# The product of values and exponentials in the tensor-product loop, moved from VectorE to GpSimd

## The chip, the cores and the metric

The kernel runs on one core of one Trainium2 chip. The metric is the device time of that core in microseconds. The program is written by hand in blocks: each engine (PE is TensorE, DVE is VectorE, ACT is ScalarE, POOL is GpSimd, SP is SyncE) has its own list of instructions and runs it in order, and the engines meet only at semaphores.

## The reference

Two graph layers run over 3125 nodes and 103125 edges (50000 in both directions and a loop for each node), sorted by target. The first is an attention layer with 4 heads of 16. The second is the one that the change touches. For each edge it computes keys and values as a tensor product of the gathered node row, 9 spherical harmonics and per-edge weights, then a softmax over the edges of a node:

```python
acc = sh[:, 0:1] * (x_e @ C[:, 0, :])
for s in range(1, S):                      # S = 9
    acc = acc + sh[:, s:s + 1] * (x_e @ C[:, s, :])
return acc * w                             # k and v: [E, 8 heads, 16]
...
attn = jnp.einsum('ehd,ehd->eh', q[edge_src], k)
amax = jax.ops.segment_max(attn, edge_src, num_segments=n)
ex = jnp.exp(attn - amax[edge_src])
denom = jax.ops.segment_sum(ex, edge_src, num_segments=n)
upd = jax.ops.segment_sum(v * alpha[..., None], edge_src, num_segments=n)
```

The division by the sum of exponentials is done after the sum over edges, so inside the loop each value is only multiplied by the exponential of its head, `v * ex`. This product is the subject.

## The kernel before, in words

The edges are cut into 202 tiles of 512, each as 4 groups (Q) of 128 edges on the 128 partitions. After a preparation stage (up to 160 us) the first layer's loop runs to about 1255 us, then a stage between the layers, then the tensor-product loop from about 1385 to 3300 us, and a last stage that joins the partial sums of tiles.

The tensor-product loop is a software pipeline. In turn i each engine does a fixed list of steps, each for a tile some turns ahead or behind; the number beside a step's name in the lists is that offset. `pipelined` writes such a list as a hardware loop whose body has 4 turns (RING); `unrolled` writes out all turns, which GpSimd uses. The order within an engine is therefore the order of the list, and nothing reorders it.

The steps that matter, with their lines in the kernel before:

- GpSimd: `times_q` (L1523) multiplies the keys of a tile, kvs, by the spread queries, q_of, into kq. Then `gather_x` issues four indirect DMAs (L1513) that fetch the 512 node rows of the tile five turns ahead; each reads its 128 row numbers from the tile src_i in SBUF.
- VectorE, in this order in a turn: the second half of the weighting of keys and values (`product(1)`, L1751, bank times win), `subtract` (L1779), two outer products with a bank (L1712), `logits` (L1760, the sum of kq over each head), `weigh` (L1784, the values times the exponentials, into va), then `lo(0)` (L1730, z minus its rounded part), `outer` (L1703), `lo(1)` (L1730), `lo_last` (L1740), `outer_last` (L1720), two scans for the segment maximum (L1766, L1772) and `product(0)` (L1751), which stands beside the `product(1)` of the next turn.
- ScalarE: among copies, `weights` (L1671) writes the exponentials into the last 8 columns of each group of va.
- TensorE: 56 matmuls a turn of the tensor product (L1573), and transposes and sums; `sums` (L1601) adds va over the edges of a node, one turn after it is ready. `turn_max` (L1592) waits for the scans, `turn_x` (L1549) for `outer_last`.
- SyncE issues the loads and stores.

The tile va has two buffers, kvs four, kq one. `weigh` for tile i-2 stands in the same turn as `times_q` and `logits` for tile i-1.

Of the kernel before, what the change touches and what calls it, by code (L numbers as in the profile page):

```python
# [29 lines left out]
H0, DH = 4, 16  # L30
H1 = 8
O1 = H1 * DH
# [20 lines left out]
def need(eng, sem, n):  # L53

    if not isinstance(n, int) or n > 0:
        eng.wait_ge(sem, n)


def pipelined(eng, stages, depth=2):

    most, least = max(a for _, a in stages), min(a for _, a in stages)

    def step(it, i, b):
        for f, a in stages:
            if not isinstance(i, int) or 0 <= i + a < NST:
                f(it + (b + a) // depth, i + a, (b + a) % depth)

    first = max(1, -(-(depth - least) // depth))
    end = (NST - 1 - max(most, 0)) // depth
    for i in range(-max(most, 0), depth * first):
        step(i // depth, i, i % depth)
    with eng.Fori(first, end) as it:
        for b in range(depth):
            step(it, it * depth + b, b)
    for i in range(depth * end, NST - least):
        step(i // depth, i, i % depth)


def unrolled(stages, depth=2):

    most, least = max(a for _, a in stages), min(a for _, a in stages)
    for i in range(-most, NST - least):
        for f, a in stages:
            if 0 <= i + a < NST:
                f((i + a) // depth, i + a, (i + a) % depth)
# [25 lines left out]
def bcast(ap, axis, n):  # L114

    ap = ap.unsqueeze(axis)
    shape = list(ap.shape)
    shape[axis] = n
    return ap.broadcast_to(shape)


def gnn(nc, x, src, dst, ea64, ea9, Wq0, bq0, Wk0, bk0, Wv0, bv0, Wo0, bo0, Wf0, bf0, g0, be0,
# [3 lines left out]
    def sb(name, shape, dt=F32, where=None):  # L126
        return (where or ctx).enter_context(nc.sbuf_tensor(name, shape, dt))

    def sem(name):
        return ctx.enter_context(nc.semaphore(name))  # L130
# [4 lines left out]
    with ctx:  # L135
# [60 lines left out]
        RING = 4  # L196
# [25 lines left out]
        with ph:  # L222
# [78 lines left out]
            with nc.Block() as block:  # L301
                @block.sync
                def _(sp):

                    sp.dma_start(dst_flat[0:E].unsqueeze(0), dst.unsqueeze(0)).then_inc(lin, 16)
                    sp.dma_start(src_flat[0:E].unsqueeze(0), src.unsqueeze(0)).then_inc(lin, 16)
                    for a, b in even(0, NP):
                        sp.dma_start(xs[a:b, :, :], x.rearrange("(p j) d -> p j d", j=NJ)[a:b]).then_inc(x_in, 16)
                    sp.wait_ge(near_in, 32)
                    for k in range(6):  # L310
                        need(sp, filled[k % 4], 16 * (k // 4))
                        sp.dma_start(*fills[k]).then_inc(filled[k % 4], 16)
# [452 lines left out]
        with ph:  # L765
            RING = 4
# [16 lines left out]
            def edge_sem(name):  # L783
                edge_sems.append(nc.alloc_semaphore(name=name))
                return edge_sems[-1]
# [13 lines left out]
            score_ready, exp_done, feat_ready = edge_sem("score_ready"), edge_sem("exp_done"), edge_sem("feat_ready")  # L799
# [597 lines left out]
        with ph:  # L1397
            RING = 4
# [13 lines left out]
            va = [sb(f"va{b}", [P, Q, O1 + H1], F32, ph) for b in range(2)]  # L1412
# [7 lines left out]
            kvs = [sb(f"kvs{b}", [P, Q, 2 * O1], F32, ph) for b in range(RING)]  # L1420
# [10 lines left out]
            below_ready, exp_done, max_copied = sem("below_ready"), sem("exp1_done"), sem("max_copied")  # L1431
            va_ready, sum_mm, rows_cp = sem("va_ready"), sem("sum1_mm"), sem("rowt_cp")
# [13 lines left out]
            with nc.Block() as block:  # L1446
# [57 lines left out]
                @block.gpsimd  # L1504
                def _(pool):
                    def gather_x(it, i, b):

                        if i < RING:
                            return

                        need(pool, x_mm, i - RING + 1)
                        for q in range(Q):
                            pool.indirect_dma_start(  # L1513
                                xg[b][:, q, :], None, h1_tab,
                                bass.IndirectOffsetOnAxis(ap=src_i[:, i * Q + q:i * Q + q + 1], axis=0))\
                                .then_inc(x_got[b], 16)

                    def times_q(it, i, b):
                        pool.wait_ge(kv_ready, i * 2 + 2)
                        pool.wait_ge(q_taken, i + 1)  # L1520

                        need(pool, attn_ready, i)
                        pool.tensor_tensor(kq[:, :].rearrange("p (q o) -> p q o", q=Q), kvs[b][:, :, 0:O1],  # L1523
                                           q_of[b % 2][:, :].rearrange("p (q o) -> p q o", q=Q), ALU.mult)\
                            .then_inc(kq_ready, 1)

                    unrolled([(times_q, -1), (gather_x, 5)], RING)

                @block.tensor
                def _(pe):  # L1530
# [156 lines left out]
                def _(dve):  # L1687
# [35 lines left out]
                    def lo(k):  # L1723

                        def stage(it, i, b):
                            dve.wait_ge(hi_out, i * 3 + k + 1)

                            need(dve, a_mm, i * 2 - 2)
                            c = slice(2 * k, 2 * k + 2)
                            dve.tensor_tensor(z_lo[b % 2][:, c, :], z[b % 2][:, c, :], z_hi[b % 2][:, c, :].bitcast(F32),  # L1730
                                              ALU.subtract).then_inc(lo_out, 1)
                        return stage
# [12 lines left out]
                    def product(half):  # L1745
                        def stage(it, i, b):
                            if half == 0:
                                need(dve, kq_ready, i - RING + 1)
                                dve.wait_ge(w_in[b % 2], 16 * (2 * it + b // 2 + 1))
                            dve.wait_ge(a_mm, i * 2 + half + 1)  # L1750
                            dve.tensor_tensor(kvs[b][:, 2 * half:2 * half + 2, :], wsb[b % 2][:, 2 * half:2 * half + 2, :],  # L1751
                                              bank[6 + half][:, :].rearrange("p (q o) -> p q o", q=2), ALU.mult)\
                               .then_inc(kv_ready, 1)
                        return stage
# [24 lines left out]
                        dve.tensor_tensor(below[b % 2][:, :], attn[b % 2][:, :], bank[SHARED][:, 0:Q * H1], ALU.subtract)\  # L1779
                           .then_inc(below_ready, 1)  # L1780

                    def weigh(it, i, b):
                        dve.wait_ge(exp_done, i + 1)
                        dve.tensor_tensor(va[b % 2][:, :, 0:O1].rearrange("p q (h d) -> p q h d", d=DH),  # L1784
                                          kvs[b][:, :, O1:2 * O1].rearrange("p q (h d) -> p q h d", d=DH),
                                          bcast(va[b % 2][:, :, O1:O1 + H1], 3, DH), ALU.mult).then_inc(va_ready, 1)

                    pipelined(dve, [(product(1), -1), (subtract, -2), (outer_spread, 2), (logits, -1), (weigh, -2), (lo(0), 1),
                                    (outer, 2), (lo(1), 1), (lo_last, 1), (outer_last, 3), (segment_max, -1),
                                    (product(0), 0)], RING)  # L1790

# [215 lines left out]
```

## Time and profile before

| | us |
|---|---|
| median of 3 runs (lowest, highest) | 3428.14 (3427.87, 3428.89) |
| the profiled execution, its own time | 3427.73 |
| its span | 3426.0 |
| busy in the span: PE, DVE, ACT, POOL | 3082.6, 2736.1, 1975.9, 2385.2 |
| granted TensorE clock, mean | 0.941 of full |
| L1784, DVE, 202 products of values and exponentials | 682 ns each |
| L1523, POOL, 202 products of keys and queries | 261.8, 1296 ns each |
| L1513, POOL, 792 gathers | 1133.0, 1431 ns each |

A busy time is the sum over an engine's instructions, not the share that it sets of the end. Instructions of VectorE overlap by some tens of ns, so the spacing of starts is shorter than the mean duration. In a row, "idle before" is the time in which the engine stood still ahead of these instructions, and what ended it.

### The profile page before, as it was taken

How to read it: one execution, taken by the hardware profiler on the slowest of the kernel's cores; microseconds unless marked ns; L12 is line 12 of the kernel's file. 1: busy time of each engine (PE TensorE's matmuls, PEld its weight loads, DVE VectorE, ACT ScalarE, POOL GpSimd, SP SyncE). 2: the span in 40 equal slices, each digit the busy share in tenths (PEclk: the TensorE clock that was granted, in tenths of full speed). 3: DMA queues.
4: the chain of work that ended last, by engine and by line, in shares of the span. 5: the costliest groups of instructions: out<-in, count | busy, mean ns of one | idle time of the engine just before them, and what ended most of it. 6: DMA issues, size and time to landing. Idle time of an engine off the chain costs nothing. (4 is left out here: it accounts for less than half of the span.)

```text
span 3426.0 us, 84186 instructions
## 1 busy us (share of the span) xinstructions
PE 3082.6 (90%) x23119; PEld 2878.2 (84%) x23119; DVE 2736.1 (80%) x4974; ACT 1975.9 (58%) x4762; POOL 2385.2 (70%) x1997
## 2 busy tenths in 40 slices
PE   2099999999999943899999999999999999999964
PEld 1088888888888842799999999999999999999953
DVE  5366666666666643899999999999999999999953
ACT  1033333333333331788888888888888888888830
POOL 3577777777777755577777777777777777777630
PEclk9599999999999965899999999999999999999975
DMA  7599999999999962777777777777777777777721
GB/s 297 164 272 279 281 277 281 277 281 278 281 279 281 275 204 70 194 215 213 214 215 216 215 216 216 216 217 213 214 215 216 215 216 216 216 216 214 219 83 36
DMA packets 807557, 763.44 MB, mean 223 GB/s; under 512 B 399265, under 2 KB 668032, under 8 KB 806734
## 3 DMA queue, kind: packets, MB, share of 16 engines
q1 hardware_dynamic: 630826, 641.34, 62.0%
q0 software_dynamic: 56640, 87.65, 11.9%
q10 hardware_dynamic: 120030, 33.79, 4.5%
q8 instruction: 21, 0.34, 0.0%
q14 instruction: 40, 0.32, 0.0%
HBM read 471.62 MB, written 291.76 MB: 223 GB/s over the span
## 5 line engine op out<-in xcount | busy, mean ns | idle before, releaser
L1513 POOL DMA_INDIRECT xg<-h_tab,src_i x792 | 1133.0, 1431 | 220.5 <-issue 192.0
L809 POOL DMA_INDIRECT kv<-kv_tab,src_i x808 | 799.4, 989 | 246.1 <-issue 245.2
L1573 PE MATMUL bank<-C_hi,z_hi 128*128 128x256 f32 x4040 | 657.5, 293 | 0.1
L1573 PE MATMUL bank<-C_lo,z_hi 128*128 128x256 f32 x4040 | 603.8, 279 | 0.0
L1573 PEld LDWEIGHTS bank<-C_hi,z_hi 128*128 128x128 f32 x4040 | 530.6, 189 | 1.1 <-issue 0.3
L1573 PEld LDWEIGHTS bank<-C_lo,z_hi 128*128 128x128 f32 x4040 | 530.6, 188 | 0.0
L933 DVE TENSOR_TENSOR wsb<-bank,b 128x512 f32<-128x512 f32 x404 | 279.4, 691 | 297.4 <-PE bank L997 297.3
L1573 PE MATMUL bank<-C_hi,z_lo 128*128 128x256 f32 x3232 | 510.4, 280 | 0.0
L1625 ACT ACTIVATE z_hi<-z 128x1024 fp32r<-128x1024 f32 x404 | 426.5, 1056 | 142.1 <-PE bank L1573 137.8
L1730 DVE TENSOR_TENSOR z_lo<-z,z_hi 128x1024 fp32r<-128x1024 f32 x404 | 492.5, 1219 | 4.0 <-ACT z_hi L1625 3.9
L1523 POOL TENSOR_TENSOR kq<-kvs,q_of 128x512 f32<-128x512 f32 x202 | 261.8, 1296 | 310.8 <-DVE kvs L1751 310.8
L997 PE MATMUL bank<-W,hid 128*128 128x256 f32 x1616 | 446.6, 399 | 3.0 <-DVE wsb L933 2.0
L1573 PEld LDWEIGHTS bank<-C_hi,z_lo 128*128 128x128 f32 x3232 | 435.6, 188 | 0.0
L997 PEld LDWEIGHTS bank<-W,hid 128*128 128x128 f32 x1616 | 274.9, 190 | 93.4 <-DVE wsb L933 64.9
L1616 ACT ACTIVATE xT<-bank 64x256 f32<-64x256 f32 x808 | 306.3, 379 | 57.9 <-PE bank L1549 48.6
L867 ACT ACTIVATE hid<-bank,b 128x512 f32<-128x512 f32 x202 | 138.8, 687 | 331.0 <-PE bank L987 331.0
L1642 ACT ACTIVATE same<-drow,dst_e 128x128 f32<-128x128 int16 x808 | 259.0, 391 | 5.1
L1712 DVE TENSOR_TENSOR z<-bank,xT 128x512 f32<-128x512 f32 x404 | 256.5, 671 | 0.0
L1751 DVE TENSOR_TENSOR kvs<-win,bank 128x512 f32<-128x512 f32 x404 | 252.0, 659 | 1.9 <-PE bank L1573 1.9
L1703 DVE TENSOR_TENSOR z<-xT,sh 128x1024 f32<-128x1024 f32 x202 | 246.3, 1219 | 3.4 <-DMA sh<-sh_tab 3.4
L1601 PE MATMUL bank<-va,same 128*128 128x136 f32 x1616 | 229.6, 285 | 0.9 <-ACT rowt L1679 0.9
L957 PEld LDWEIGHTS bank<-feat,same 128*128 128x128 f32 x1616 | 212.0, 192 | 10.4
(259 smaller groups left out, 5203.6 us busy)
## 6 DMA issues: line engine op xcount, KB each, us to landing
w_tab<-wsb SPq DMA_DIRECT2D x202, 512.0 KB, 3.5
sh<-sh_tab SPq DMA_DIRECT2D x404, 256.0 KB
win<-w_tab SPq DMA_DIRECT2D x202, 512.0 KB, 4.7
sum_edge<-rowt SPq DMA_DIRECT2D x202, 288.0 KB, 3.7
q_edge<-zq SPq DMA_DIRECT2D x202, 256.0 KB
qs<-q_edge SPq DMA_DIRECT2D x202, 256.0 KB
sum_edge<-rows ACTq DMA_DIRECT2D x202, 136.0 KB
qs<-q_edge SPq DMA_DIRECT2D x202, 128.0 KB
```

The lines of the kernel that those rows point to most:

```text
L809: pool.indirect_dma_start(kv[b][:, q, :], None, kv0_tab, bass.IndirectOffsetOnAxis(ap=src_i[:, i * Q + q:i * Q + q + 1], axis=0))\
L933: dve.tensor_tensor(wsb[b][:, 2 * half:2 * half + 2, :], bank[6][:, :].rearrange("p (q o) -> p q o", q=2), bcast(b2[:, :], 1, 2), ALU.add) ...
L997: ins = nc.tensor.matmul(bank[6][:, r * 2 * O1:(r + 1) * 2 * O1], hid[b % 2][:, 2 * half + r, :], W2[:, :], start=True, stop=True)
L1513: pool.indirect_dma_start(xg[b][:, q, :], None, h1_tab, bass.IndirectOffsetOnAxis(ap=src_i[:, i * Q + q:i * Q + q + 1], axis=0))\
L1523: pool.tensor_tensor(kq[:, :].rearrange("p (q o) -> p q o", q=Q), kvs[b][:, :, 0:O1], q_of[b % 2][:, :].rearrange("p (q o) -> p q o", q=Q) ...
L1573: ins = nc.tensor.matmul(bank[6 + q // 2][:, (q % 2) * 2 * O1:(q % 2 + 1) * 2 * O1], zt[b % 2][:, c, e], ct[:, c, :], start=(n == 0), stop ...
L1616: ins = nc.scalar.activation(of_half(xT[b % 2][f, :], r), bank[0][g, 0:2 * P].rearrange("p (h e) -> p h e", e=P), ACT.Copy)
L1625: nc.scalar.activation(z_hi[b % 2][:, 2 * k:2 * k + 2, :], z[b % 2][:, 2 * k:2 * k + 2, :], ACT.Copy).then_inc(hi_out, 1)
L1642: ins = nc.scalar.activation(same[b][:, q, :], drow[b % 2][:, q * P:(q + 1) * P], ACT.Square, bias=dst_e[:, bass.ds(i * Q + q, 1)], scale= ...
L1712: dve.tensor_tensor(z[b % 2][:, 2 + c, :], bank[SH_BANK + c][:, :], xT[b % 2][:, :], ALU.mult)\
L1730: dve.tensor_tensor(z_lo[b % 2][:, c, :], z[b % 2][:, c, :], z_hi[b % 2][:, c, :].bitcast(F32), ALU.subtract).then_inc(lo_out, 1)
L1751: dve.tensor_tensor(kvs[b][:, 2 * half:2 * half + 2, :], wsb[b % 2][:, 2 * half:2 * half + 2, :], bank[6 + half][:, :].rearrange("p (q o) ...
```

## The change

VectorE's step `weigh` is taken out of its list and put into GpSimd's, between `times_q` and `gather_x`, for the same tile (offset -2) and with the same operands and the same wait for the exponentials. As GpSimd now reads the values in kvs, VectorE waits, ahead of writing kvs[b], for the product of four tiles before (`va_ready`).

```diff
@@ -1524,7 +1524,13 @@
                                            q_of[b % 2][:, :].rearrange("p (q o) -> p q o", q=Q), ALU.mult)\
                             .then_inc(kq_ready, 1)
 
-                    unrolled([(times_q, -1), (gather_x, 5)], RING)
+                    def weigh(it, i, b):
+                        pool.wait_ge(exp_done, i + 1)
+                        pool.tensor_tensor(va[b % 2][:, :, 0:O1].rearrange("p q (h d) -> p q h d", d=DH),
+                                           kvs[b][:, :, O1:2 * O1].rearrange("p q (h d) -> p q h d", d=DH),
+                                           bcast(va[b % 2][:, :, O1:O1 + H1], 3, DH), ALU.mult).then_inc(va_ready, 1)
+
+                    unrolled([(times_q, -1), (weigh, -2), (gather_x, 5)], RING)
 
                 @block.tensor
                 def _(pe):
@@ -1746,6 +1752,7 @@
                         def stage(it, i, b):
                             if half == 0:
                                 need(dve, kq_ready, i - RING + 1)
+                                need(dve, va_ready, i - RING + 1)
                                 dve.wait_ge(w_in[b % 2], 16 * (2 * it + b // 2 + 1))
                             dve.wait_ge(a_mm, i * 2 + half + 1)
                             dve.tensor_tensor(kvs[b][:, 2 * half:2 * half + 2, :], wsb[b % 2][:, 2 * half:2 * half + 2, :],
@@ -1779,13 +1786,7 @@
                         dve.tensor_tensor(below[b % 2][:, :], attn[b % 2][:, :], bank[SHARED][:, 0:Q * H1], ALU.subtract)\
                            .then_inc(below_ready, 1)
 
-                    def weigh(it, i, b):
-                        dve.wait_ge(exp_done, i + 1)
-                        dve.tensor_tensor(va[b % 2][:, :, 0:O1].rearrange("p q (h d) -> p q h d", d=DH),
-                                          kvs[b][:, :, O1:2 * O1].rearrange("p q (h d) -> p q h d", d=DH),
-                                          bcast(va[b % 2][:, :, O1:O1 + H1], 3, DH), ALU.mult).then_inc(va_ready, 1)
-
-                    pipelined(dve, [(product(1), -1), (subtract, -2), (outer_spread, 2), (logits, -1), (weigh, -2), (lo(0), 1),
+                    pipelined(dve, [(product(1), -1), (subtract, -2), (outer_spread, 2), (logits, -1), (lo(0), 1),
                                     (outer, 2), (lo(1), 1), (lo_last, 1), (outer_last, 3), (segment_max, -1),
                                     (product(0), 0)], RING)
 
```

In the built program the lines after L1526 move by 6 or 7. GpSimd's list in the middle of the loop; kq is the product with the queries, va the weighted values, xg a gather's buffer (four gathers in a row). Before:

```order
L1523 TENSOR_TENSOR kq<-kvs0,q_of0 128x512
L1513 DMA xg2<-h1_tab,src_i 128x64 x4
L1523 TENSOR_TENSOR kq<-kvs1,q_of1 128x512
L1513 DMA xg3<-h1_tab,src_i 128x64 x4
L1523 TENSOR_TENSOR kq<-kvs2,q_of0 128x512
```

Now:

```order
L1523 TENSOR_TENSOR kq<-kvs0,q_of0 128x512
L1529 TENSOR_TENSOR va1<-kvs3,va1 128x4x128
L1513 DMA xg2<-h1_tab,src_i 128x64 x4
L1523 TENSOR_TENSOR kq<-kvs1,q_of1 128x512
L1529 TENSOR_TENSOR va0<-kvs0,va0 128x4x128
L1513 DMA xg3<-h1_tab,src_i 128x64 x4
```

The product of va stands behind each kq and ahead of the four gathers of the turn.

VectorE's list over the same place; z_lo, z_hi and z are the parts of the outer product, attn the logits. Before:

```order
L1712 TENSOR_TENSOR z<-bank,xT 128x512 x2
L1760 TENSOR_REDUCE attn<-kq 128x32
L1784 TENSOR_TENSOR va<-kvs,va 128x4x128
L1730 TENSOR_TENSOR z_lo<-z,z_hi 128x1024
L1703 TENSOR_TENSOR z<-xT,sh 128x1024
```

Now (L1718, L1767, L1736 and L1709 are the former L1712, L1760, L1730 and L1703):

```order
L1718 TENSOR_TENSOR z<-bank,xT 128x512 x2
L1767 TENSOR_REDUCE attn<-kq 128x32
L1736 TENSOR_TENSOR z_lo<-z,z_hi 128x1024
L1709 TENSOR_TENSOR z<-xT,sh 128x1024
```

The subtraction into z_lo now follows the reduction directly. The lists of TensorE, ScalarE and SyncE are the same in both.

## Rows read from the trace of the kernel before

**Rows 1.** Windows: stretch, its length, busy us by engine, granted clock, DMA share, GB/s.
```profile
1500.00:3300.00 1800.00, 1793.58 (x14857) 1745.90 (x14855) 1737.91 (x2852) 1471.35 (x3414) 1313.96 (x933) 1.00 0.76 213
```
**Rows 2.** One line, 2200 to 2800 us: count, ns min/median/max, first and last start.
```profile
L1523 POOL TENSOR_TENSOR kq<-kvs,q_of x64: 1288/1297/1305, 2200.0 to 2792.6; 128x512 f32<-128x512 f32 x64
```
**Rows 3.** Timeline of VectorE, one turn: start us, us, instruction, idle before.
```profile
2415.02 1.25 DVE L1751 TENSOR_TENSOR kvs<-win,bank 128x512 f32<-128x512 f32 x2
2416.19 0.17 DVE L1779 TENSOR_TENSOR below<-attn,bank 128x32 f32<-128x32 f32 x1
2416.29 1.27 DVE L1712 TENSOR_TENSOR z<-bank,xT 128x512 f32<-128x512 f32 x2
2417.68 0.69 DVE L1760 TENSOR_REDUCE attn<-kq 128x32 f32<-128x512 f32 x1
2418.28 0.68 DVE L1784 TENSOR_TENSOR va<-kvs,va 128x512 f32<-128x512 f32 x1
2418.88 1.22 DVE L1730 TENSOR_TENSOR z_lo<-z,z_hi 128x1024 fp32r<-128x1024 f32 x1
2420.01 1.22 DVE L1703 TENSOR_TENSOR z<-xT,sh 128x1024 f32<-128x1024 f32 x1
2421.15 1.22 DVE L1730 TENSOR_TENSOR z_lo<-z,z_hi 128x1024 fp32r<-128x1024 f32 x1
...
2424.06 0.41 DVE L1772 TENSOR_TENSOR_SCAN seg_max<-mask,upto_max 32x128 f32<-32x128 bf16 x1
2424.41 1.25 DVE L1751 TENSOR_TENSOR kvs<-win,bank 128x512 f32<-128x512 f32 x2
```
**Rows 4.** Timeline of GpSimd over the same turn.
```profile
2416.35 1.30 POOL L1523 TENSOR_TENSOR kq<-kvs,q_of 128x512 f32<-128x512 f32 x1 [1.29 <-DVE kvs L1751]
2417.79 0.98 POOL L1513 DMA_INDIRECT xg<-h_tab,src_i  x1
2419.08 1.83 POOL L1513 DMA_INDIRECT xg<-h_tab,src_i  x1 [0.30 <-issue]
2421.22 1.96 POOL L1513 DMA_INDIRECT xg<-h_tab,src_i  x1 [0.30 <-issue]
2423.49 0.94 POOL L1513 DMA_INDIRECT xg<-h_tab,src_i  x1 [0.31 <-issue]
2425.73 1.30 POOL L1523 TENSOR_TENSOR kq<-kvs,q_of 128x512 f32<-128x512 f32 x1 [1.30 <-DVE kvs L1751]
```
**Rows 5.** Waits from 1500 to 3300 us: total us, times, longest us.
```profile
POOL kq L1523 <- DVE kvs L1751: 279.4, 191, 8.2
...
DVE attn L1760 <- POOL kq L1523: 13.1, 49, 1.3
```
**Rows 6.** Groups, TensorE weight loads, 1500 to 3300: busy us, mean ns | idle before.
```profile
L1549 PEld LDWEIGHTS bank<-ident,xg 128*128 128x128 f32 x374 | 52.0, 139 | 24.9
L1592 PEld LDWEIGHTS bank<-ident,seg_max 128*128 128x128 f32 x192 | 26.7, 139 | 21.1 <-DVE seg_max L1772 2.8
```
**Rows 7.** Timelines of VectorE and GpSimd in the first layer's loop.
```profile
603.13 0.41 DVE L923 TENSOR_TENSOR feat<-kv,feat 128x256 f32<-128x256 f32 x1
...
603.25 1.12 POOL L809 DMA_INDIRECT kv<-kv_tab,src_i  x1 [0.30 <-issue]
```
**Rows 8.** Timeline of GpSimd in the preparation stage.
```profile
6.46 0.28 POOL L348 TENSOR_SCALAR_AFFINE_SELECT ident<-ident 128x128 f32<-128x128 f32 x1 [0.24 <-POOL qn L346]
6.71 0.28 POOL L351 TENSOR_SCALAR_AFFINE_SELECT row_l<-row_l 128x128 f32<-128x128 f32 x1
```
**Rows 9.** Timeline of ScalarE in the same turn: the exponentials of va.
```profile
2416.54 0.22 ACT L1671 ACTIVATE va<-below 128x32 f32<-128x32 f32 x1
```
**Rows 10.** Timeline of GpSimd between the layers: a fill behind a gather.
```profile
1270.56 0.95 POOL L1053 DMA_INDIRECT own<-sum_edge,last_i  x1 [0.30 <-issue]
1271.50 2.78 POOL L1120 MEMSET sh_rows<- 128x3200 f32 x1
```

## Prediction, made before the change was run

> **What bounds the kernel now.** I read the split of the span into windows first, because the share of busy time on the page mixes stages. From 1500 to 3300 us, which is the loop that the change touches, TensorE is busy for 1793.58 of 1800 us at full clock, VectorE for 1737.91 and GpSimd for 1313.96 [rows 1]. Two engines look full and GpSimd seems to have a quarter of its time free. That does not say which of the two sets the pace, so I followed one turn in the order of time.
>
> The product kq of GpSimd starts 64 times between 2200.0 and 2792.6 us [rows 2]: 592.6 / 63 = 9.406 us a turn. The loop makes 202 of them, so 201 intervals hold 1890.6 us of the span of 3426.0.
>
> In the turn that begins with the products of L1751, VectorE ends the second of them at 2415.02 + 1.25 = 2416.27 [rows 3] and GpSimd starts kq at 2416.35 [rows 4]. kq takes 1.30 and ends at 2417.65; the reduction L1760, which reads it, starts at 2417.68, so 0.03 later. From there VectorE starts the next instruction every 0.60 (L1784 at 2418.28, L1730 at 2418.88), and from L1730 it runs without a pause for the profile to name until the next pair L1751 ends at 2424.41 + 1.25 = 2425.66; kq follows at 2425.73 [rows 3, 4]. The ring closes: 1.30 (kq) + 0.03 + 0.60 (L1760) + 0.60 (L1784) + 6.85 (L1730 to the next kq) = 9.38 us. So the pace is set by a ring that passes through VectorE and GpSimd, and every fourth turn L1760 comes 0.1 later, with its wait for kq listed 49 times [rows 5], which makes the mean 9.406.
>
> TensorE is close behind and not in front: its weight loads wait ahead of L1549 for 24.9 us and ahead of L1592 for 21.1 us over some 190 turns [rows 6], 0.24 us a turn together. Part of that is hidden under running matmuls. I take half, 0.12, so TensorE alone could turn in about 9.28 us; its bound lies between 9.16 and 9.40. This is the most that any relief of VectorE can bring: about 0.12 x 201 = 24 us.
>
> GpSimd's turn: after kq 0.14, gathers of 0.98, 1.83, 1.96 and 0.94 with 0.30 between them, ending at 2424.43, and then 1.30 us of waiting for L1751 [rows 4]. The wait is 279.4 us in all [rows 5]. The added instruction must fit into these 1.30 us.
>
> **A resource that the totals don't show.** The four gathers do the same work, yet two take twice as long. The one at 2419.08 lies on L1730 (2418.88 to 2420.10), the one at 2421.22 on the second L1730 (2421.15 to 2422.37); the short ones start under L1760 and under L1720 or the scans [rows 3, 4]. L1730 reads two tiles of SBUF; L1712 and L1751 read one of them from a bank. If a gather needs 0.94 and the rest is waiting, it was let go at 2419.97 and 2422.24, both 0.13 before L1730's end. In the first layer's loop the same happens in small: the gather at 603.25 takes 1.12, beside L923 (two SBUF inputs, 603.13 to 603.54), so it was let go at 603.43, 0.11 before that end [rows 7]. So an operation of VectorE with two SBUF inputs keeps GpSimd from reading while it runs. Whether GpSimd holds up VectorE in the same way can't be seen: kq now lies only under L1779, L1712 and the start of L1760, none of which has two SBUF inputs [rows 3, 4]. That is the open question.
>
> The Trainium skill, "SBUF — State Buffer", section "Who interferes with whom", says that a VectorE instruction with two SBUF inputs and a GpSimd instruction that reads SBUF exclude each other, and that whoever issues first keeps the other fully out. The trace agrees with it in the one direction that it shows.
>
> **The change part by part.** Removed from VectorE: 202 L1784 of 0.68, each worth 0.60 from start to start. Added on GpSimd: 202 products of the same 128x512, between kq and the four gathers.
>
> - Its length w. The nearest row is kq, 1.288 to 1.305 us for the same number of elements with two SBUF inputs [rows 2]. The new one reads kvs in rows of 128 and repeats each exponential 16 times. On VectorE such reading costs nothing visible (0.68, against 1.27 for the pair L1712 of the same size) [rows 3], so I take 1.30. It can't be less than kq; the patterns might make it longer, and I keep 1.60 as the far end.
> - Its start d after kq. Two selections of GpSimd that follow each other start 0.25 apart with 0.28 of length each, so -0.03 [rows 8]; a gather starts 0.14 after kq [rows 4]. I take 0.03. Its wait costs nothing: the exponentials of that tile end at 2416.54 + 0.22 = 2416.76 [rows 9], 0.9 before kq ends.
> - What VectorE gains. With L1784 gone, L1730 could start 0.60 after L1760, at 2418.28. The new product would by then run from 2417.68 to 2418.98. If GpSimd keeps VectorE out in the way the rows show for the reverse, L1730 starts at 2418.98 + e. e is -0.12 if it is let go as early as the gathers are, and I allow +0.12 as the mirror of it; I take -0.05. So L1730 starts no earlier than before (2418.88): the 0.60 gained is spent waiting. The ring is then 1.30 (kq) + d + 1.30 (new product) + e + 6.85 = 9.45 + d + e = 9.43.
> - What GpSimd must still do. Count from the start S of the first L1730. The first gather lies on it and ends at S + 1.09 + 0.94 = S + 2.03; the second starts at S + 2.33, lies on the second L1730 (S + 2.27) and ends at S + 4.30, as the third does now; the others end at S + 5.55 and S + 6.83. The next kq can start x after that, while the ring above wants it at S + 6.85. For x a fill starts directly behind a gather (1270.56 + 0.95 to 1271.50), and a gather 0.30 behind a gather [rows 10, 4]. I take 0.10, nearer to the fill, as kq is no gather. So GpSimd's own turn is 2.60 + d + e + 6.83 + 0.10 = 9.51, and this is the longer ring: all of the slack of 1.30 is used and 0.1 more.
> - The late start of L1760 in every fourth turn now lies beside the new product and costs nothing.
> - VectorE's new wait in front of L1751 is for a product of four tiles before, done some three turns (28 us) earlier, and costs nothing while the instruction handling hides behind the scans in front of it (0.41 of L1772). Behind it stand L1751 and so kq; uncovered it would cost its handling on each turn, which no row shows by itself, and I bound it by the 0.1 us of the fourth turns.
> - The sums of TensorE, L1601, read the result six us later and stay covered. SyncE, ScalarE and TensorE keep their instructions.
>
> Sum: 9.51 - 9.406 = 0.10 a turn, x 201 = 21 us. The last tile's product adds 0.6. The profiled execution took 3427.73, with 1.7 around its span, and lies 0.4 below the median of the runs, 3428.14. So I predict 3449 us. About 7 us, 0.2%, is what a measurement can tell from nothing.
>
> One figure of the skill speaks for more: the same page ("A bandwidth-pool intuition that's wrong") puts the restart of a blocked GpSimd DMA at about 115 ns after the end of VectorE's operation, where the rows here have it about 0.13 us before. With e = +0.115 the sum would be 9.68 and the time 3482.
>
> **Bounds.** With d -0.03, e -0.12, x 0: 9.30 a turn, 3407 us. With d 0.14, e 0.12, x 0.30: 9.99 a turn, 3545 us. Several such ends at once are unlikely.
>
> **Rivals.**
> - Faster: GpSimd doesn't hold VectorE up. Then L1730 starts at 2418.28, VectorE's ring is 9.38 - 0.60 = 8.78, and GpSimd, whose first gather then finds L1730 nearly done and takes about 1.15, comes to about 8.7. TensorE sets 9.28, giving 3404 us. For it: no row shows VectorE held, and the first gather starts its read under L1760 with no visible effect on L1784. Against: both would read through whatever kept the gathers waiting for 0.9 and 1.0 us, and the gather's own read is too short to prove anything.
> - Same: the hold is there, but d and e are at their low ends and x is near zero, so that the turn is 9.37 to 9.44. It gives 3421 to 3435. Rows 8 speak for it, the 0.14 and 0.30 around gathers against.
> - Much slower: the product with repeated exponentials takes 1.60 rather than 1.30. It decides as soon as it goes beyond 1.2, because the slack is gone by then; then each 0.1 us costs 20 us. At 1.60 the turn is 9.81 and the time 3510. If instead VectorE shuts out the product in the middle of its run, for the 1.0 us of L1730, the end is similar: 8.7 + 1.0 = 9.7, 3487 us.
> - The change doesn't do what it says: that the product would wait for its exponentials and hold the gathers back. The 0.9 us of rows 9 excludes this.
>
> **How the numbers follow.** Forecast, 3436 to 3480: 0.46. Faster rival: 0.23. Same: 0.18. Much slower: 0.13. So faster 0.24 (a little of the low end), same 0.17, slower 0.59. The range reaches from the TensorE floor to just under the product of 1.60: 3402 to 3498. The forecast's own range is 3436 to 3480.
>
> **What would show it.** Right: the wait of kq for L1751 shrinks from 1.30 to near nothing, an idle time or a longer L1730 appears on VectorE behind L1760, the first gather takes about 1.9, and the turn is 9.5 with TensorE idle for 0.2. Wrong: L1730 starts 0.60 after L1760 at its usual 1.22, or the new product takes much over 1.3, or gathers that start under L1730 take 0.94.

## The result

The changed kernel takes 3405.04 us (median of 3 runs, 3403.82 to 3406.14) against 3428.14: ratio 0.9932, 95% interval 0.9912 to 0.9951. It is faster by 23 us. The time lies inside the range that was given, but the forecast was slower, 3449, and that direction was wrong. The time is that of the rival called "faster", 3404 us, though not by that rival's mechanism, as the runs below show.

The profiled execution of the changed kernel has a span of 3403.3 us, 22.7 less than before. The line numbers are those of the changed file: L1736 is the former L1730, L1709 the former L1703, L1758 the former L1751, L1767 the former L1760, L1598 and L1555 the former L1592 and L1549. First the windows view of the stretch of [rows 1], in the same columns:

```profile
1500.00:3300.00 1800.00, 1779.66 (x14893) 1750.45 (x14892) 1694.57 (x2671) 1483.86 (x3424) 1317.80 (x1141) 0.99 0.75 214
```

The loop now ends ahead of 3300, so the last part of the stretch is no loop and lowers the busy times. The pace is read better from the starts of kq and of the moved product (the view of one line, as [rows 2]: lengths in ns, minimum, median, maximum, then first and last start):

```profile
L1523 POOL TENSOR_TENSOR kq<-kvs,q_of x65: 1284/1293/1302, 2201.9 to 2796.7; 128x512 f32<-128x512 f32 x65
...
L1529 POOL TENSOR_TENSOR va<-kvs,va x65: 1052/1062/1077, 2203.2 to 2798.0; 128x512 f32<-128x512 f32 x65
```

(2796.7 - 2201.9) / 64 = 9.294 us a turn, 0.112 less than the 9.406 of [rows 2]. Times 201 turns that is 22.5 us: the loop accounts for nearly all of the difference of 22.7. The second line holds the first surprise: the product on GpSimd takes 1.06 us, less than kq.

One turn of VectorE, as [rows 3]:

```profile
2406.34 1.27 DVE L1718 TENSOR_TENSOR z<-bank,xT 128x512 f32<-128x512 f32 x2
2407.72 0.69 DVE L1767 TENSOR_REDUCE attn<-kq 128x32 f32<-128x512 f32 x1
2408.32 1.47 DVE L1736 TENSOR_TENSOR z_lo<-z,z_hi 128x1024 fp32r<-128x1024 f32 x1
2409.72 1.21 DVE L1709 TENSOR_TENSOR z<-xT,sh 128x1024 f32<-128x1024 f32 x1
2411.08 1.23 DVE L1736 TENSOR_TENSOR z_lo<-z,z_hi 128x1024 fp32r<-128x1024 f32 x1
```

And of GpSimd, as [rows 4]:

```profile
2406.39 1.30 POOL L1523 TENSOR_TENSOR kq<-kvs,q_of 128x512 f32<-128x512 f32 x1 [1.30 <-DVE kvs L1758]
2407.64 1.07 POOL L1529 TENSOR_TENSOR va<-kvs,va 128x512 f32<-128x512 f32 x1
2408.85 1.81 POOL L1513 DMA_INDIRECT xg<-h_tab,src_i  x1
2410.96 0.95 POOL L1513 DMA_INDIRECT xg<-h_tab,src_i  x1 [0.30 <-issue]
2412.21 0.95 POOL L1513 DMA_INDIRECT xg<-h_tab,src_i  x1 [0.30 <-issue]
2413.46 0.94 POOL L1513 DMA_INDIRECT xg<-h_tab,src_i  x1 [0.30 <-issue]
2415.66 1.29 POOL L1523 TENSOR_TENSOR kq<-kvs,q_of 128x512 f32<-128x512 f32 x1 [1.26 <-DVE kvs L1758]
```

Three things are to be seen. The first L1736 takes 1.47 instead of 1.22. If the extra 0.25 us is waiting, it read from 2408.57 on, 0.14 before the product's end at 2408.71. Only one gather is long now (1.81), where two were. The second starts at 2410.96, 0.12 ahead of the second L1736 (2411.08), and takes 0.95. That L1736 is late: it starts 0.15 us behind the end of L1709, where before the second L1730 started 0.08 ahead of the end of L1703 [rows 3]; the waits below show what it waits for. With the old spacing it would have started at 2410.85, ahead of the gather. And GpSimd still waits 1.26 us for its next kq: it has taken up a product of 1.06 and lost nothing of its slack, because a gather that used to wait 1.0 us no longer does.

The waits of the same stretch, as [rows 5], and TensorE's weight loads, as [rows 6]:

```profile
POOL kq L1523 <- DVE kvs L1758: 271.8, 191, 7.0
...
ACT q_of L1663 <- PE bank L1566: 85.4, 190, 1.8
...
DVE z_lo L1736 <- ACT z_hi L1631: 28.6, 154, 0.9
```

```profile
L1555 PEld LDWEIGHTS bank<-ident,xg 128*128 128x128 f32 x374 | 51.7, 138 | 25.1
L1598 PEld LDWEIGHTS bank<-ident,seg_max 128*128 128x128 f32 x192 | 26.8, 140 | 1.2 <-DVE seg_max L1779 1.1
```

The idle time ahead of L1598 has gone from 21.1 to 1.2 us; that ahead of L1555 is as it was (25.1), so I take it to belong to how the loads follow each other. ScalarE now waits for TensorE on every turn (L1663: 190 times, 85.4 us; before, at L1657, 3 times, 5.0 us), and VectorE waits for ScalarE (154 times, 28.6 us; before, at L1730, once, 0.5 us). The chain of waits runs out from TensorE.

A stretch that lies wholly inside the loop shows the same. In the windows view the first two busy times are TensorE's matmuls and its weight loads, then VectorE, ScalarE and GpSimd. Before, then after:

```profile
1500.00:3200.00 1700.00, 1700.00 (x14100) 1655.61 (x14099) 1654.94 (x2714) 1404.40 (x3255) 1273.63 (x905) 1.00 0.77 215
...
1500.00:3200.00 1700.00, 1700.00 (x14271) 1675.16 (x14270) 1627.02 (x2563) 1428.24 (x3295) 1270.95 (x1098) 1.00 0.76 218
```

TensorE is drawn as busy throughout in both, at full clock, so its busy time tells nothing; but in the same 1700 us it now does 14271 matmuls instead of 14100, 1.2% more, as the turn is 1.2% shorter.

### The profile page after: what moved, and what is told of

Same layout as the page of the kernel before. It is cut to its first block and busy times, and to the rows that moved or that the text cites. A ratio compares the mean times of both kernels' runs of the same rounds, so it can differ in the third digit from the quotient of the medians.

```text
span 3403.3 us, 84290 instructions
## 1 busy us (share of the span) xinstructions
PE 3059.4 (90%) x23119; PEld 2877.7 (85%) x23119; DVE 2682.0 (79%) x4772; ACT 1982.0 (58%) x4762; POOL 2379.3 (70%) x2199
## 5 line engine op out<-in xcount | busy, mean ns | idle before, releaser
L1513 POOL DMA_INDIRECT xg<-h_tab,src_i x792 | 919.5, 1161 | 220.3 <-issue 188.9
L1736 DVE TENSOR_TENSOR z_lo<-z,z_hi 128x1024 fp32r<-128x1024 f32 x404 | 538.6, 1333 | 37.8 <-ACT z_hi L1631 32.4
L1718 DVE TENSOR_TENSOR z<-bank,xT 128x512 f32<-128x512 f32 x404 | 257.2, 674 | 1.5
L1758 DVE TENSOR_TENSOR kvs<-win,bank 128x512 f32<-128x512 f32 x404 | 252.0, 659 | 2.1 <-PE bank L1579 2.1
L1709 DVE TENSOR_TENSOR z<-xT,sh 128x1024 f32<-128x1024 f32 x202 | 245.8, 1217 | 3.9 <-DMA sh<-sh_tab 3.9
L1607 PE MATMUL bank<-va,same 128*128 128x136 f32 x1616 | 222.6, 281 | 0.9 <-ACT rowt L1685 0.9
```

Source lines behind the costliest of these rows:

```text
L1513: pool.indirect_dma_start(xg[b][:, q, :], None, h1_tab, bass.IndirectOffsetOnAxis(ap=src_i[:, i * Q + q:i * Q + q + 1], axis=0))\
L1718: dve.tensor_tensor(z[b % 2][:, 2 + c, :], bank[SH_BANK + c][:, :], xT[b % 2][:, :], ALU.mult)\
```

## The experiments

Theory A, formed on this trace: before, the ring through VectorE and GpSimd set the turn of 9.38 us; after, TensorE sets it at 9.29. GpSimd's product does keep VectorE's L1736 out, but it costs less than L1784 did. The ring is then 1.30 (kq) - 0.05 + 1.06 - 0.14 + 6.85 = 9.02 us, hidden under TensorE. Rivals: the ring still sets the turn and has only got shorter; or VectorE is not kept out at all. Each ratio is to runs of the kernel before made beside the run, with medians of 3426.84, 3427.29 and 3427.57 us. The expectations call the lines by their numbers in the kernel before.

**No product at all.** The step leaves GpSimd's list, VectorE's new wait goes with it, `sums` waits for the exponentials instead, and the value columns of va are filled once:

```diff
-                    unrolled([(times_q, -1), (weigh, -2), (gather_x, 5)], RING)
+                    for k in range(2):
+                        pool.memset(va[k][:, :, 0:O1], 1.0).then_inc(va_ready, 1)
+                    unrolled([(times_q, -1), (gather_x, 5)], RING)
```

> The changed kernel without any product of values and exponentials: the value columns of va are set to 1 once, so the sums are of ones (this part of the computation is left out). Theory A (TensorE sets the turn of 9.29 us after the change, the product costs nothing any more): 3404 us, within 4 of the changed kernel's 3405, and the first L1730 of a turn back at 1.22 us. Rival B (the changed kernel's turn is still set by the ring of VectorE and GpSimd, which has become shorter than 9.38 by 0.1): without the product that ring falls to 8.8 us and the time falls by more than 10 us below 3405, as far as TensorE lets it.

Measured: 3403.92 us (3402.61 to 3404.38), ratio 0.9932 (0.9915 to 0.9948). The changed kernel has the same ratio. So the product costs nothing there any more, and 3404 is what the rest of the kernel takes. VectorE in this run, grouped by line from 1500 to 3300 us (busy, mean ns | idle before):

```profile
L1734 DVE TENSOR_TENSOR z_lo<-z,z_hi 128x1024 fp32r<-128x1024 f32 x378 | 461.7, 1221 | 76.6 <-ACT z_hi L1629 76.5
```

The same line of the changed kernel:

```profile
L1736 DVE TENSOR_TENSOR z_lo<-z,z_hi 128x1024 fp32r<-128x1024 f32 x379 | 506.0, 1335 | 33.6 <-ACT z_hi L1631 28.6
```

Without the product the mean is back at 1221 ns, and the 44 us that it is shorter in sum appear as more waiting for ScalarE. Relief of VectorE is passed on as idle time. The windows view of this run:

```profile
1500.00:3200.00 1700.00, 1700.00 (x14270) 1675.16 (x14269) 1585.69 (x2561) 1428.06 (x3293) 1040.37 (x915) 1.00 0.76 218
```

VectorE is busy for 41 us less than in the changed kernel and GpSimd for 231 less, while TensorE's weight loads take the same 1675.16 us and their number differs by one. That is the strongest sign that TensorE sets the turn; no run changed TensorE's own work to show it directly.

**A spare reduction in the ring, before and after.** VectorE reduces a constant 128x128 tile behind the reduction of kq, in both kernels:

```diff
+                    def spare(it, i, b):
+                        dve.tensor_reduce(spare_t[:, :], ident[:, :].rearrange("p (g d) -> p g d", d=DH), AX.X, ALU.add)
...
-(logits, -1), 
+(logits, -1), (spare, 0), 
```

> The kernel before with one spare reduction (128x128 to 128x8, nobody reads it) on VectorE behind L1760, inside the ring of VectorE and GpSimd. Theory A (before, this ring set the turn of 9.38 us): start to start it takes about 0.20 us, all of it is added to each turn, + 40 us, 3468. Rival B (TensorE already set the turn before, and the change gained by something else): no more than + 10 us.

> The changed kernel with the same spare reduction at the same place. Theory A (TensorE sets the turn, the ring has 0.26 us to spare, and L1730 is held back there anyway by GpSimd's product): no change, 3405 within 4 us; the first L1730 of a turn gets shorter by as much as it starts later (1.46 to about 1.26). Rival B (the ring still sets the turn): + 20 to + 40 us.

Measured: before with it 3471.83 us, ratio 1.0128 (1.0111 to 1.0144), so + 44.5; after with it 3404.19 us, 0.9933 (0.9916 to 0.9949), so nothing. The starts of kq in the first:

```profile
L1524 POOL TENSOR_TENSOR kq<-kvs,q_of x63: 1287/1296/1306, 2202.2 to 2799.2; 128x512 f32<-128x512 f32 x63
```

(2799.2 - 2202.2) / 62 = 9.629, 0.22 a turn more. VectorE in the first:

```profile
2406.41 0.27 DVE L1758 TENSOR_REDUCE spare_t<-ident 128x8 f32<-128x128 f32 x1
2406.60 0.68 DVE L1788 TENSOR_TENSOR va<-kvs,va 128x512 f32<-128x512 f32 x1
```

and in the second:

```profile
2407.30 0.28 DVE L1765 TENSOR_REDUCE spare_t<-ident 128x8 f32<-128x128 f32 x1
2407.50 1.27 DVE L1737 TENSOR_TENSOR z_lo<-z,z_hi 128x1024 fp32r<-128x1024 f32 x1
```

The same instruction costs its full spacing (0.19 here) where the ring sets the turn and nothing where TensorE does. In the second, the subtraction starts 0.20 later, counted from the reduction of kq, and is 0.20 shorter (1.27 against 1.47): it was waiting for GpSimd's reads all the same. This shows that a ring through VectorE set the pace before and does not after. That the ring passes through kq as well is read from the starts: L1760 starts 0.03 us behind kq's end [rows 3, 4], and with the spare product behind the gathers (below), where VectorE waits 1.08 us for kq, its counterpart starts 0.04 behind it.

**The product twice.** Once into a spare tile, then into va:

```diff
+                        pool.tensor_tensor(again[:, :, :].rearrange("p q (h d) -> p q h d", d=DH),
+                                           kvs[b][:, :, O1:2 * O1].rearrange("p q (h d) -> p q h d", d=DH),
+                                           bcast(va[b % 2][:, :, O1:O1 + H1], 3, DH), ALU.mult).then_inc(va_ready, 1)
                         pool.tensor_tensor(va[b % 2][:, :, 0:O1].rearrange("p q (h d) -> p q h d", d=DH),
```

> The changed kernel with the product done twice on GpSimd, once into a spare tile, once into va. Theory A (GpSimd's product keeps VectorE's L1730 out until its reads are done): ring = 1.30 + 3 x about 1.0 of overlap-corrected products, that is 1.30 - 0.05 + 1.06 - 0.05 + 1.06 - 0.14 + 6.85 = 10.03 us a turn, 3553 us; the first L1730 of a turn measures 1.22 + 1.2 = 2.4 to 2.5 us. Rival B (L1730's extra 0.24 us in the changed kernel has another cause and VectorE isn't kept out): GpSimd's own turn is 8.0 + 1.0 = 9.0 us, below TensorE's 9.29, so 3405 us, and L1730 stays at 1.46.

Measured: 3553.88 us, ratio 1.0368 (1.0351 to 1.0386). Theory A's 3553 is met (its "3 x" should read two products, as its sum has); the rival's 3405 is out. Timelines of VectorE and of GpSimd in one turn:

```profile
2406.33 0.69 DVE L1772 TENSOR_REDUCE attn<-kq 128x32 f32<-128x512 f32 x1 [0.21 <-POOL kq L1524]
2406.94 2.48 DVE L1741 TENSOR_TENSOR z_lo<-z,z_hi 128x1024 fp32r<-128x1024 f32 x1
...
2406.25 1.07 POOL L1531 TENSOR_TENSOR again<-kvs,va 128x512 f32<-128x512 f32 x1
2407.26 1.06 POOL L1534 TENSOR_TENSOR va<-kvs,va 128x512 f32<-128x512 f32 x1
```

L1741 took 2.48: 1.22 of its own from 2408.20 on, 0.12 before the second product ends at 2408.32. In the turn ahead of it the second product lost the race:

```profile
2396.98 1.38 DVE L1741 TENSOR_TENSOR z_lo<-z,z_hi 128x1024 fp32r<-128x1024 f32 x1
2398.28 2.08 DVE L1714 TENSOR_TENSOR z<-xT,sh 128x1024 f32<-128x1024 f32 x1
...
2396.22 1.05 POOL L1531 TENSOR_TENSOR again<-kvs,va 128x512 f32<-128x512 f32 x1
2397.24 2.04 POOL L1534 TENSOR_TENSOR va<-kvs,va 128x512 f32<-128x512 f32 x1
```

There VectorE slipped in between the two, the product waited a full 1.0 for it, and the next VectorE operation then waited for the product (2.08). Either order costs about the same: from one first L1741 to the next it is 9.96 us in this turn and 10.05 in the one above, up to 2416.99. So theory A's sum, which knew only one order, met the time partly by luck. The two turns agree with the Trainium skill, "SBUF — State Buffer", section "Who interferes with whom": whoever is first keeps the other fully out. The rows ahead of the change could show it in one direction only; here both stand. A run further down does not follow it by the recorded starts.

**A dense second operand.** Ones in a 128x512 tile in place of the repeated exponentials:

```diff
-                                           bcast(va[b % 2][:, :, O1:O1 + H1], 3, DH), ALU.mult).then_inc(va_ready, 1)
+                                           flat[:, :, :].rearrange("p q (h d) -> p q h d", d=DH), ALU.mult).then_inc(va_ready, 1)
```

> The product on GpSimd takes a dense 128x512 tile of ones as its second input instead of the exponentials repeated 16 times (the weighting is left out, the values pass unchanged). Theory A (the product is shorter than kq, 1.06 against 1.29, because of the repeated operand): its length becomes 1.27 to 1.31 us, L1730 is held 0.2 longer (1.68), the ring is 9.26 and the time stays at 3405 to 3410. Rival B (it is shorter because it stands directly behind kq, or because of where its output lies): it stays at 1.06.

Measured: 3404.26 us, ratio 0.993 (0.9911 to 0.995; one further execution took 8423.5 us, which nothing here explains). Timelines of VectorE and GpSimd:

```profile
2406.26 1.69 DVE L1740 TENSOR_TENSOR z_lo<-z,z_hi 128x1024 fp32r<-128x1024 f32 x1
...
2409.01 1.23 DVE L1740 TENSOR_TENSOR z_lo<-z,z_hi 128x1024 fp32r<-128x1024 f32 x1
...
2405.57 1.29 POOL L1532 TENSOR_TENSOR va<-kvs,flat 128x512 f32<-128x512 f32 x1
2407.01 1.80 POOL L1514 DMA_INDIRECT xg<-h_tab,src_i  x1
2409.12 1.94 POOL L1514 DMA_INDIRECT xg<-h_tab,src_i  x1 [0.30 <-issue]
```

The length is 1.29, as kq's, so the repeated operand is what made it 1.06. L1740 grows from 1.47 to 1.69, by nearly the same. The second gather is held again (1.94): the second L1740 now starts 0.11 ahead of it. GpSimd has almost no wait left. Still the time is the same: even a product as long as the prediction took fits under TensorE's 9.29, though only just.

**A spare product behind the gathers, in two kinds.** In one run GpSimd multiplies a constant tile by itself behind the four gathers, in the other by a second constant tile:

```diff
+                    def spare(it, i, b):
+                        pool.wait_ge(va_ready, min(i + 2, NST) + i)
+                        pool.tensor_tensor(again[:, :, :], flat[:, :, :], flat[:, :, :], ALU.mult).then_inc(va_ready, 1)
...
+                    unrolled([(times_q, -1), (weigh, -2), (gather_x, 5), (spare, -3)], RING)
```

> The changed kernel with a spare product of two constant dense tiles (128x512) on GpSimd behind the four gathers of the turn. It shows x, the time from the end of a gather to the start of a product, which the prediction put at 0.10 us between 0.00 and 0.30; I expect 0.0 to 0.15. GpSimd then needs 8.0 + x + 1.30 = about 9.4 us in a turn. Theory A (GpSimd's own turn counts as soon as it is longer than TensorE's 9.29): + 10 to + 40 us. Theory B (the spare product and VectorE's scans and L1740 hold each other up as well): more than + 40 us.

> As the kernel with the spare product behind the gathers, where that product took the same constant tile twice and 1.06 us; now it takes two different dense tiles. Theory A (a product on GpSimd is cheap, 1.06, where its second operand brings nothing new to read, be it repeated 16 times or the same tile; 1.29 where it is another dense tile): 1.27 to 1.31 us, and the turn 0.23 longer, 10.24 us, 3591. Rival B (1.06 comes with a contiguous output and inputs or with constant data, and kq's 1.29 from its strided first input): 1.06 again, 3544.

Measured: 3544.39 us, ratio 1.0343 (1.0325 to 1.036), and 3595.17 us (two runs), 1.0487 (1.0466 to 1.0508). The second L1745 of a turn (the subtraction into z_lo) and GpSimd's timeline in the first:

```profile
2404.58 1.22 DVE L1745 TENSOR_TENSOR z_lo<-z,z_hi 128x1024 fp32r<-128x1024 f32 x1
...
2404.69 1.93 POOL L1515 DMA_INDIRECT xg<-h_tab,src_i  x1 [0.30 <-issue]
...
2408.17 0.94 POOL L1515 DMA_INDIRECT xg<-h_tab,src_i  x1 [0.30 <-issue]
2409.13 1.05 POOL L1539 TENSOR_TENSOR again<-flat 128x512 f32<-128x512 f32 x1
2410.13 1.28 POOL L1525 TENSOR_TENSOR kq<-kvs,q_of 128x512 f32<-128x512 f32 x1
```

x, from the end of a gather to the start of a product, is 2409.13 - 2409.11 = 0.02. I had put the turn at 9.4, for 10 to 40 us more by theory A, and was wrong: it is 10.0 (kq starts at 2400.12 and at 2410.13), 139 us more than the changed kernel. The spare product is 0.25 shorter than the 1.30 assumed, but the second gather is held for another 1.0 us: the second L1745 starts 0.11 ahead of it, where in the changed kernel it starts 0.12 behind. The size is theory B's (more than 40 us), but the cause lies with the gathers, not with the scans. The group of the spare product in the second run, from 1500 to 3250 us:

```profile
L1540 POOL TENSOR_TENSOR again<-flat 128x512 f32<-128x512 f32 x171 | 224.0, 1310 | 3.0
```

1310 ns with two different tiles against 1052 with one tile read twice, and the turn longer by as much (51 us / 201 = 0.25). The rival, that the constant or contiguous operands make it short, is out. So on GpSimd a product of this size takes 1.3 us where its operands are two dense tiles and 1.06 where the second is repeated 16 times or is the first itself. Why is not shown.

**The product later in the turn.** Behind the first gather, and behind the second:

```diff
-                    unrolled([(times_q, -1), (weigh, -2), (gather_x, 5)], RING)
+                    unrolled([(times_q, -1), (gather_part((0,)), 5), (weigh, -2), (gather_part((1, 2, 3)), 5)], RING)
...
+                    unrolled([(times_q, -1), (gather_part((0, 1)), 5), (weigh, -2), (gather_part((2, 3)), 5)], RING)
```

> The changed kernel with the product between the first and the second gather of its turn instead of ahead of all four. It then becomes ready when L1730 has begun, about 0.5 us into it. Theory A (whoever reads first keeps the other out): L1730 has its usual 1.22, the product waits for it and then keeps out L1703, which measures 1.8 to 2.1 instead of 1.21; the ring is about 9.58 us, 3463 us. Rival B (VectorE's next operation follows without letting GpSimd in): the product takes 2 us or more, VectorE loses nothing, and the time is 3405.

> The product between the second and the third gather of its turn. In the run with the product between the first and the second gather, the first L1730 of a turn took 2.68 us: it was kept out from its own start, 0.51 us before the product's recorded start. Theory A (the product holds the port from when it is queued, while a gather ahead of it is still being worked on, and not only from its recorded start): L1730 is kept out through two gathers and the product, about 0.99 + 0.30 + 0.95 + 1.08 behind the end of kq, so it takes 3.8 to 4.2 us and the turn is 11 us or more, 3750 us or above. Rival B (only what has started holds the port): L1730 starts ahead of the second gather, takes 1.22 and holds that gather back as before (1.8 to 1.9 us); the product comes at 3.3 us behind kq's end and gets in between L1703 and the second L1730, holding that one back by 0.5 to 1.0 us: turn 9.3 to 10.0, 3405 to 3550 us.

Measured: 3588.07 us, ratio 1.0469 (1.0452 to 1.0487), and 3476.84 us, 1.0143 (1.0126 to 1.016). The same product, started 1.2 and 2.8 us later behind kq, costs 183 and 72 us against the changed kernel. For the first neither theory's time holds (3463 and 3405); for the second, the rival's range does (3405 to 3550). The first (VectorE, GpSimd):

```profile
2404.55 2.68 DVE L1748 TENSOR_TENSOR z_lo<-z,z_hi 128x1024 fp32r<-128x1024 f32 x1
...
2404.06 0.99 POOL L1539 DMA_INDIRECT xg<-h_tab,src_i  x1
...
2405.06 1.08 POOL L1529 TENSOR_TENSOR va<-kvs,va 128x512 f32<-128x512 f32 x1
```

I expected L1748, which starts 0.51 ahead of the product, to run its 1.22 and the product to wait. It is the other way: L1748 took 2.68, 1.46 more than its own 1.22. So it read from 2406.01 on, 0.13 before the product's end, and was kept out from its own start. By the recorded starts, the one that came second went first. The second:

```profile
2408.09 1.22 DVE L1748 TENSOR_TENSOR z_lo<-z,z_hi 128x1024 fp32r<-128x1024 f32 x1
2409.23 1.22 DVE L1721 TENSOR_TENSOR z<-xT,sh 128x1024 f32<-128x1024 f32 x1
2410.39 2.06 DVE L1748 TENSOR_TENSOR z_lo<-z,z_hi 128x1024 fp32r<-128x1024 f32 x1
...
2408.89 1.24 POOL L1539 DMA_INDIRECT xg<-h_tab,src_i  x1 [0.30 <-issue]
2410.16 1.22 POOL L1529 TENSOR_TENSOR va<-kvs,va 128x512 f32<-128x512 f32 x1
```

Here two gathers stand between kq and the product, and the first L1748 runs freely; the second is held for 0.84 and starts to read 0.15 before the product's end. The idea that a queued product keeps VectorE out through everything ahead of it (3750 us or more) is out. A product may keep VectorE out already while the one gather ahead of it is worked on, but not through the whole of it: in the first run L1748 started 0.50 us before that gather's end and was held, in the second L1721 started 0.90 before it (2409.23 against 2410.13) and took its usual 1.22, while the product took 1.22 instead of 1.06. What exactly holds L1748 in the first run stays open.

## Why the prediction was wrong, point by point

The step that failed is GpSimd's own turn, which the prediction added up to 9.51 us and called the longer ring. With the measured terms it is 9.02, and with the second gather no longer held it is 8.03 (9.29 less the wait of 1.26), so TensorE's 9.29 sets the turn. In detail:

- **What bounds the kernel now**: right. A ring with VectorE in it set 9.38 us; the spare reduction cost 44.5 us there. That it also passes through kq rests on the starts alone.
- **TensorE's own turn, 9.28**: right, 9.294. That half of the idle time of the weight loads is real was a guess without a reason, and its size was luck: of the two rows one went to 1.2 us, 0.10 us a turn, and the other didn't move.
- **GpSimd keeps VectorE out**: right in kind. L1736 was 0.25 us longer, and 1.26 us longer with the product twice.
- **The length w, "It can't be less than kq"**: wrong. 1.06 against the 1.30 taken. The bound below rested on the count of elements alone, and the row on which it rested was of another kind of operand. I kept an end above for the repeated operand (1.60) and none below.
- **d, e and x**: taken as 0.03, -0.05 and 0.10, measured -0.05, -0.14 and 0.02. Each measured value lies at the low end of its row, or just beyond it (d had -0.03 and e -0.12 as ends). Their sum was to be 0.08 and is -0.17.
- **GpSimd's own turn, "2.60 + d + e + 6.83 + 0.10 = 9.51, and this is the longer ring"**: this is the step that turned the sign. With w, d, e and x as measured it is 2.36 - 0.19 + 6.83 + 0.02 = 9.02, below TensorE. By the sum each half of the error would have been enough alone: the right w gives 9.27, which no run tested and which is within 0.02 of TensorE's, and the right d, e and x give 9.26 (the dense operand is that case, 3404.26 us). I took three middle values and one from the wrong kind, all on the same side, in a sum that had to be right within 0.2 us of 9.5.
- **The second gather held**: a term of 1.0 us taken over from the turn before, and wrong here. Whether it is held hangs on 0.1 us: in the changed kernel the second L1736 waits for ScalarE and starts 0.12 behind the gather, so only one gather is held and GpSimd keeps 1.26 us of slack. With the dense operand and with the spare product behind the gathers it starts 0.11 ahead, and the gather takes 1.94 and 1.93. So the term would have held in the turn that I forecast, with its product of 1.30.
- **The rival "faster", 3404**: its number is right and its first half is wrong. It said that VectorE would not be held, and that the first gather would take 1.15 us (it took 1.81). Only TensorE's floor, which it took from the same guess, was right. The forecast and this rival differed in two things, the hold and the ring's length, and I had bound them together: a hold with the low-end values was priced only as "same", down to 3421, though the lower bound of the sum, 3407, stands just above the rivals.
- **VectorE's new wait ahead of L1758**: costs nothing, as said. L1758 starts 0.34 us behind the scan in front of it, L1751 did so 0.35 behind it [rows 3]. VectorE in the changed kernel:

```profile
2404.72 0.41 DVE L1779 TENSOR_TENSOR_SCAN seg_max<-mask,upto_max 32x128 f32<-32x128 bf16 x1
2405.06 1.25 DVE L1758 TENSOR_TENSOR kvs<-win,bank 128x512 f32<-128x512 f32 x2
```

- **The restart after a hold**: by the recorded times it lies 0.12 to 0.15 us ahead of the end of the instruction that held, on both sides. The Trainium skill, "SBUF — State Buffer", section "A bandwidth-pool intuition that's wrong", gives about 115 ns behind VectorE's end for a blocked GpSimd DMA; it tells this of a `tensor_copy`, and no run here has that case.

## What to carry to other kernels

Where two engines take turns in a ring, and a third is 0.1 us behind it, moving an instruction from one of the two to the other gains the difference to the third at most, and it can lose far more by where it lands: against the changed kernel, the same product cost nothing directly behind kq, 72 us behind two gathers and 183 us behind one. For each operation that is moved to GpSimd, read what VectorE does at that moment and how many of its inputs lie in SBUF. And where the terms of a ring are known only between two bounds, add it up with the low ends and with the high ends too: if the low sum comes down to the turn of the next engine (here 9.30 against TensorE's 9.28), that engine's time is a main case and not a tail.

## What the runs showed of the hardware that I had not expected

- A product of 128x512 on GpSimd takes 1.29 to 1.31 us with two dense operands and 1.05 to 1.06 with the second repeated 16 times or the same as the first.
- VectorE operations with two SBUF inputs wait for GpSimd's product from their start and read 0.12 to 0.15 us before its end; gathers, delayed by VectorE in the same way, take 1.8 to 2.0 us instead of 0.94.
- A product directly behind a gather kept VectorE out 0.51 us before the product's own recorded start. A VectorE instruction that started 0.93 us before such a product was not held.
- On GpSimd, a product starts 0.05 us before the recorded end of the product ahead of it, 0.02 behind the end of a gather, and a gather starts 0.14 behind the end of a product.
